# Top-k attention: layer norm and row copy on ScalarE, division on GpSimd, reciprocals one step later

## The edit

Four pieces of the top-k phase move. The normalised rows `xn` are made by ScalarE (a scale and a bias for each row) in place of VectorE, and GpSimd makes the bias, minus mean times reciprocal deviation, in two small operations (`nmr`). ScalarE copies a sequence's rows out of PSUM (`orow`); VectorE takes the reciprocals from that copy one unit later than before, and GpSimd does the division, which VectorE did. The maximum times minus the scale (`nmx`) goes from GpSimd to ScalarE. TensorE may write `r_ps` again after ScalarE's copy, where it waited for the division. The other phases keep their code.

```diff
+        nmr = sb("nmr", [T, G]) if topk else None
+        orow = sb("orow", [T, 2, H, VM]) if topk else None
...
-        def sequence_hooks(u, first, units):
+        def sequence_hooks(u, first, units, later=0):
-            c = lagged(u, NU + LO, first, units)
+            c = lagged(u, NU + LO + later, first, units)
...
             def rstd_of(g):
                 pool.wait_ge(s_var, g + 1)
+                if topk:
+                    after(pool, s_xn, g)
                 nc.gpsimd.tensor_tensor(rstd[:, :], vareps[:, :], r.neg_half[:, :], ALU.pow).then_inc(s_rstd, 1)
-
-            def scale_maximum(i, u):
-                n = NS * i + u
-                after(pool, s_exp, n - 1)
-                after_alone(pool, s_top, n + 1)
-                nc.gpsimd.tensor_scalar(nmx[:, u % 2, :], top[:, u % 2, :, 0], -SCALE, None, ALU.mult
-                                        ).then_inc(s_dif, 1)
+                if topk:
+                    pool.wait_ge(s_rstd, g + 1)
+                    nc.gpsimd.tensor_tensor(nmr[:, :], mv[:, :, 0], rstd[:, :], ALU.mult).then_inc(s_nmr, 1)
+                    after_alone(pool, s_nmr, 2 * g + 1)
+                    nc.gpsimd.tensor_scalar(nmr[:, :], nmr[:, :], -1.0, None, ALU.mult).then_inc(s_nmr, 1)
...
+            def divide_rows(i, b):
+                m = G * i + b
+                if b % G == 0:
+                    after(pool, s_onps, i)
+                pool.wait_ge(s_rden, m + 1)
+                nc.gpsimd.tensor_tensor(on[:, b % G, :].rearrange("p (h d) -> p h d", d=D), orow[:, b % 2, :, 0:D],
+                                        rden[:, b % 2, :].rearrange("p (h a) -> p h a", a=1).broadcast_to([T, H, D]),
+                                        ALU.mult).then_inc(s_norm, 1)
...
             def body(i, par, first, units, pre, ln):
-                for u in range(NS if units else 1):
-                    if topk and units:
-                        scale_maximum(i, u)
-                    c = lagged(u, 1, first, units)
+                for u in range(NS if units else PGT + 1):
+                    c = lagged(u, 1, first, units) if units or u == 0 else None
                     if topk and c is not None:
                         pick(i, c)
+                    b = sequence_hooks(u, first, units, 1) if topk else None
+                    if b is not None:
+                        divide_rows(i, b)
...
+            def ln_apply(g, bs=range(G)):
+                if bs[0] == 0:
+                    after(act, s_xT, g)
+                    act.wait_ge(s_nmr, 2 * g + 2)
+                for b in bs:
+                    last = nc.scalar.activation(xn[:, b:b + 1, :], r.x[:, bass.ds(G * g + b, 1), :], ACT.Identity,
+                                                scale=rstd[:, b:b + 1], bias=nmr[:, b:b + 1])
+                if bs[-1] == G - 1:
+                    last.then_inc(s_xn, 1)
+
+            def rows_out(i, b):
+                m = G * i + b
+                after(act, s_norm, m - 1)
+                act.wait_ge(s_otr, m + 1)
+                nc.scalar.copy(orow[:, b % 2], r_ps[:, :].rearrange("p (h c) -> p h c", c=32)[:, :, 0:VM]
+                               ).then_inc(s_rows, 1)
...
                     if units and topk:
                         n = NS * i + u
+                        act.wait_ge(s_top, n + 1)
+                        nc.scalar.activation(nmx[:, u % 2, :], top[:, u % 2, :, 0], ACT.Copy, scale=-SCALE
+                                             ).then_inc(s_dif, 1)
                         after(act, s_probT, n - 3)
                         act.wait_ge(s_cut, n + 1)
                         act.wait_ge(s_dif, n + 1)
...
+                    b = sequence_hooks(u, first, units) if topk else None
+                    if b is not None:
+                        rows_out(i, b)
+                    if topk and ln and u in APPLY:
+                        ln_apply(i + 2, [b for b in range(G) if APPLY[b] == u])
...
+            def reciprocals(i, b):
+                m = G * i + b
+                after(dve, s_norm, m - 1)
+                dve.wait_ge(s_rows, m + 1)
+                nc.vector.reciprocal(rden[:, b % 2, :], orow[:, b % 2, :, D]).then_inc(s_rden, 1)
...
-                    if ln and u in APPLY:
+                    if ln and u in APPLY and not topk:
                         ln_apply(i + 2, [b for b in range(G) if APPLY[b] == u])
-                    b = sequence_hooks(u, first, units)
-                    if b is not None:
+                    b = sequence_hooks(u, first, units, 1 if topk else 0)
+                    if b is not None and topk:
+                        reciprocals(i, b)
+                    elif b is not None:
                         normalise(i, b)
...
-                after(pe, s_norm, m)
+                after(pe, s_rows if topk else s_norm, m)
                 for g in range(NU):
                     last = nc.tensor.transpose(r_ps[:, g * T:(g + 1) * T], oT[:, b % 2, g * T:(g + 1) * T],
                                                r.ident[:, :])
...
-                        after(pe, s_norm, G * i + (1 if window else 2) if units else G * i)
+                        after(pe, s_rows if topk else s_norm,
+                              G * i + (1 if window else 2) if units else G * i)
```

More of the change, by code:

```diff
@@ L393, in attention_phase @@
         s_mask = sem("mask")
+        s_nmr, s_rows = sem("nmr"), sem("rows")
         s_oT, s_otr, s_rden, s_norm = sem("oT"), sem("otr"), sem("rden"), sem("norm")
@@ L609, in prologue @@
             def prologue():
+                if topk:
+                    ln_apply(0)
                 modulate(0)
@@ L613, in prologue @@
                 values_out(0, 0)
+                if topk:
+                    ln_apply(1)
             def body(i, par, first, units, pre, ln):
@@ L707, in ln_variance @@
                 after_alone(dve, s_stats, g + 1)
+                if topk:
+                    after_alone(dve, s_nmr, 2 * g)
                 for b in range(G):
@@ L811, in prologue @@
                 ln_variance(0)
-                ln_apply(0)
+                if not topk:
+                    ln_apply(0)
                 low_keys(0)
@@ L816, in prologue @@
                 ln_variance(1)
-                ln_apply(1)
+                if not topk:
+                    ln_apply(1)
                 for w in range(NV):
```

## The program it belongs to

```python
def _ln(x):
    m = x32.mean(-1, keepdims=True)
    v = jnp.mean((x32 - m) ** 2, axis=-1, keepdims=True)
    return (x32 - m) * jax.lax.rsqrt(v + EPS)

def _topk_cross_attn(h, ctx, w_q, b_q, w_kv, b_kv, w_co, b_co):
    q = (h @ w_q + b_q).reshape(B, L, H, D)              # H = 16, D = 8
    kv = (ctx @ w_kv + b_kv).reshape(B, Lc, 2, H, D)     # Lc = 77
    scores = jnp.einsum('bqhd,bkhd->bhqk', q, k) / jnp.sqrt(D)
    top_s, top_i = jax.lax.top_k(scores, TOPK)           # TOPK = 16
    attn = jax.nn.softmax(top_s, axis=-1)
    vg = jnp.take_along_axis(v, top_i)
    o = jnp.einsum('bhqk,bhqkd->bqhd', attn, vg).reshape(B, L, C)
    return o @ w_co + b_co
```

## Where the time went without the edit

| | before |
|---|---|
| median of three executions | 3612.17 us (3602.59 to 3619.89) |
| the profiled execution's own time | 3625.12 us |
| its span | 3623.3 us |
| PE busy | 3124.1 us (86%) |
| VectorE (DVE) busy | 2815.1 us (78%) |
| ScalarE (ACT) busy | 2170.7 us (60%) |
| GpSimd (POOL) busy | 1200.7 us (33%) |

### Its profile

The page is one execution under the profiler, slowest core; times in us unless marked ns, Lnnn a source line. Parts: engine busy times, 40 slices in busy tenths (PEclk is TensorE's granted clock), DMA queues, the critical chain, the costliest instruction groups (busy, mean ns, idle before and its releaser), DMA issues. The chain is left out here.

```text
span 3623.3 us, 94656 instructions
## 1 busy us (share of the span) xinstructions
PE 3124.1 (86%) x32127; PEld 2081.4 (57%) x32127; DVE 2815.1 (78%) x12664; ACT 2170.7 (60%) x5124; POOL 1200.7 (33%) x1534
## 2 busy tenths in 40 slices
PE   2999967777777769889999997889999998879999
PEld 2445534444444437656666665556666665558887
DVE  5677759999999978678887666968887765966665
ACT  1566645555555647557776565637776665646665
POOL 2000026666666656521112112531112211531221
PEclk9999978888889879989999898989999999979999
DMA  5000000000000000034444340024444431000000
GB/s 130 12 13 13 13 9 8 8 8 8 6 9 8 7 2 1 19 98 106 106 105 105 89 100 6 1 76 107 106 108 100 102 94 41 1 23 10 13 13 16
DMA packets 135427, 162.89 MB, mean 45 GB/s; under 512 B 40742, under 2 KB 85414, under 8 KB 134566
## 3 DMA queue, kind: packets, MB, share of 16 engines
q1 hardware_dynamic: 114182, 121.62, 13.5%
q0 software_dynamic: 12160, 26.04, 3.1%
q10 hardware_dynamic: 8608, 9.18, 1.0%
HBM read 13.81 MB, written 4.19 MB: 5 GB/s over the span
## 5 line engine op out<-in xcount | busy, mean ns | idle before, releaser
L1253 ACT ACTIVATE attn_pT<-attn_t 128x512 f32<-128x512 f32 (+1 forms) x1024 | 555.6, 596 | 333.9 <-PE attn_t L1510 333.8
L1370 DVE TENSOR_REDUCE attn_mx<-attn_s 128x4 f32<-128x512 f32 (+1 forms) x1024 | 549.7, 579 | 155.7 <-PE attn_s L1495 154.7
L636 ACT ACTIVATE topk_prob<-topk_s,topk_nmx 128x77 f32<-128x77 f32 x1024 | 248.3, 326 | 318.6 <-POOL topk_nmx L532 212.5
L1495 PEld LDWEIGHTS attn_s<-packed_keys,packed_queries 32*128 32x128 f32 x4096 | 280.7, 192 | 164.2 <-DVE attn_mx L1370 95.4
L1168 POOL DMA_DIRECT2D packed_queries<-attn_om x256 | 142.7, 558 | 655.7 <-ACT attn_om L1246 651.7
L1495 PE MATMUL attn_s<-packed_keys,packed_queries 32*128 32x128 f32 (+1 forms) x4096 | 346.0, 290 | 13.1 <-DVE attn_mx L1370 7.1
L1535 PE MATMUL attn_o<-attn_pT,attn_vp 128*18 128x128 f32 (+1 forms) x8192 | 331.0, 280 | 0.0
L538 POOL TENSOR_SCALAR topk_mask<-topk_work 128x308 f32<-128x308 f32 x256 | 252.9, 988 | 225.3 <-DVE topk_work L779 223.3
L927 PE MATMUL topk_t<-ident,topk_prob 128*77 128x128 f32 x1024 | 188.0, 314 | 136.7 <-POOL topk_prob L542 136.3
L1510 PE MATMUL attn_t<-packed_queries,packed_keys 32*128 32x128 f32 (+1 forms) x4096 | 302.8, 266 | 0.0
L927 PEld LDWEIGHTS topk_t<-ident,topk_prob 128*77 128x77 f32 x1024 | 140.8, 172 | 247.5 <-issue 141.1
(11 more groups left out here) (311 smaller groups left out, 7835.7 us busy)
## 6 DMA issues: line engine op xcount, KB each, us to landing
packed_queries<-attn_qT SPq DMA_DIRECT2D x720, 64.0 KB, 2.2
packed_keys<-attn_kT SPq DMA_DIRECT2D x384, 64.0 KB, 2.1
packed_queries<-attn_om POOLq DMA_DIRECT2D x256, 64.0 KB, 2.4
packed_queries<-zero_rows SPq DMA_DIRECT2D x120, 128.0 KB, 2.7
packed_keys<-attn_kT SPq DMA_DIRECT2D x384, 39.0 KB, 2.2
kbd<-window_kT SPq DMA_DIRECT2D x512, 8.0 KB
kbd<-topk_kT SPq DMA_DIRECT2D x512, 4.8 KB
weights<-in_weights ACTq DMA_DIRECT2D x1, 3524.5 KB, 14.5
```

What stands on the lines that cost most here:

```text
L636: last = nc.scalar.activation(prob[:, u % 4, h * keys:(h + 1) * keys], s_ps[:, u % 2, h * keys:(h + 1) * keys], ACT.Exp, scale=SCALE, bias ...
L1253: nc.scalar.activation(pT[0:keys, c % 2, h, :], t_ps[0:keys, h, :], ACT.Exp, scale=SCALE).then_inc(s_exp, 1)
L1370: nc.vector.tensor_reduce(mx[:, (c // 2) % 2, 2 * k + h, :], sc, AX.X, ALU.max).then_inc(s_max, 1)
L1495: last = nc.tensor.matmul(s_ps[:, h, k * KW:(k + 1) * KW], r.qp[32 * j:32 * j + 32, buf, k, b * T:(b + 1) * T], r.kp[32 * j:32 * j + 32, b ...
```

## Forecast, written ahead of the run

VectorE was taken to bound the top-k phase. Layer norm 16 us, reciprocals and division 16, and idle time made about 38, less 2 for crowded units and phase ends: 36 of 3612, so 3576 us, between 3560 and 3596.

## On the chip

Run time stayed within half a per cent, down by 0.25%.

| | before | after |
|---|---|---|
| median of 15 executions | 3603.66 us (3597.08 to 3619.89) | 3596.54 us (3590.35 to 3602.34) |
| ratio to before | | 0.9975, 95% interval 0.9963 to 0.9987 |
| top-k phase in the profiled execution | 849.0 us | 835.3 us |

The change takes 5 to 13 us off, where 36 were forecast. The phase is measured from the end of the last addition to the rows in the window phase to the end of its own last one. The spans of the two profiled executions are not compared: the code behind the phase is the same in both, and took 2281.6 us in the one, at a mean granted clock of 0.950, and 2260.9 in the other, at 0.959.

A forecast was written before the change was run, and what follows sets the result against it.

The forecast's parts named there:

- The sum: Top-k phase: 16 us for layer norm, 16 for division, plus idle time, about 38, less 2, makes 36 us of 3612.
- The prices of 0.25 us for a layer-norm operation and 0.5 for reciprocals and division: VectorE, top-k units: 64 layer-norm operations save 16 us; about half of 0.51 us for reciprocals and division saves 16 more.
- The idle time of 2.4 and 3.3 us: VectorE's idle time ahead of the two groups of 64 operations leaving it, 2.4 and 3.3 us, should go too.
- the first one: Top-k phase, 600 to 700 us: VectorE, busy 98.35 of 100 us, bounds it; work leaving it comes off one for one.
- GpSimd was taken to stay below VectorE: GpSimd, top-k phase: loses 256 small operations, gains 64 divisions, stays below VectorE, so added work costs nothing.
- The strongest rival to the forecast: ScalarE's late exponentials delay scores and VectorE 1 us in five of 16 units: 80 us less 36, 3656 us; slower 0.06.
- ScalarE's price: ScalarE, top-k phase: 128 added operations of up to 0.41 us, 52 us; with 256 tiny ones, share at most 80%.

## Review

### Why the prediction was wrong

- **The main cause.** Moving the layer norm, the row copy and the division off VectorE made the kernel 0.25% faster (ratio 0.9975, 0.9963 to 0.9987; 3603.66 to 3596.54 us) and not 1%, because in two of the 16 units of each group, numbers 5 and 9, TensorE sets the length wherever it runs at 1.2 GHz: in unit 9 in 14 of 15 groups, in unit 5 in half of them. In unit 9 TensorE has its longest list ahead of the next scores, and the granted clock over it is 0.50 to 0.59: up to 4.6 us from its first transposes to the end of the scores, against 2.5 us in the one group where the clock stayed at 1.00. VectorE lost about 0.8 us of work there and gained a wait. With five matmuls per group, whose results nobody reads, put into TensorE's idle time and nothing else changed, the clock was 1.00 through unit 5 of all 16 groups and unit 9 of 15, unit 9 fell from 4.22 to 2.82 us, unit 5 from 3.75 to 3.00, VectorE's wait for scores between 560 and 1310 us from 31.6 us in total to 1.3, and the kernel from 3596.54 to 3562.93 us.
- **The sum was nearly right for VectorE.** The forecast was 36 us. With the same unread matmuls in the kernel before (3590.07 us) and in the changed one (3562.93 us), so that TensorE limits neither, the change is worth 27 us (uncertain by about 10, by the interval of the former run), and 31 of the top-k phase in the profiled executions. The prices of 0.25 us for a layer-norm operation and 0.5 for reciprocals and division, read from the lengths of units, hold in the units that VectorE sets: unit 11 3.05 to 2.76 us, unit 15 3.05 to 2.82, unit 13 3.32 to 2.88 with 0.11 back in unit 14, to which the reciprocals went. The idle time of 2.4 and 3.3 us that the forecast added to these shows in small part at most: with the unread matmuls in both, the stretch from the first unit to the last is 33.9 us shorter, where the two prices make 32, and the ends of the phase are 2.8 us longer.
- **The step that failed** is the first one: a stretch in which VectorE is busy for 98.35 of 100 us, so what leaves it comes off the end one for one. A mean over two groups of 16 units hides that VectorE was already waiting, or nearly so, in two of them. The kernel before had the sign of it: at 1008.43 us VectorE waits 0.44 us for scores, behind a unit 9 of 4.17 us that held 3.6 us of its own work. Above that work, units 5 and 9 took 0.84 us in a group before and 2.15 after; 1.31 us in 16 groups is 21 us, nearly all of the 22 by which the phase fell short of the forecast (13.7 us shorter in the profiled executions, not 36). The Trainium skill, in "Perfetto Trace Analysis", section "Identifying the Most-Contended Engine", says to find the engine with the highest occupancy and to optimise it first. This case agrees for 14 of the 16 units and not for the other two.
- **GpSimd was taken to stay below VectorE, and so to cost nothing.** Its share did fall (66.06 to 65.29 us in 100), but the order counted: the division (0.40 us) and two small operations (0.20 and 0.24) came to stand beside the power (1.03) ahead of one mask, whose product was ready 0.29 us ahead of unit 9 in most groups and not 0.75. TensorE began its slow list 0.14 us ahead of the unit and not 0.47. With the power and its followers one unit later the product was back at 0.76 and unit 9 fell from 4.22 to 3.74 us; the kernel took 3582.24 us (ratio to before 0.9924, 0.9895 to 0.9953). Its four executions range from 3572 us at a mean granted clock of 0.948 to 3603 at 0.930, and in the profiled one, the slowest, the phase was no shorter (837.4 us against 835.3), so what the lateness alone cost the kernel is not settled.
- **The list counted as well as the clock.** With four transposes moved out of TensorE's unit 9 into the next unit and the projection and last transposes one later, unit 9 fell to 3.30 us and the kernel to 3569.41 us. At a clock of 0.50 the unit took about 3.7 us and not 4.55, and in five groups in place of one the clock stayed at 1.00 and the unit took 2.82.
- **The strongest rival to the forecast was exponentials late on ScalarE.** That did not come: 177.9 of the 197.2 us that ScalarE idles ahead of them end with VectorE, and with the unread matmuls, which leave ScalarE's work as it is, VectorE's wait for scores was down to 1.3 us. Scores did come late and VectorE did wait, by another road, and not for long enough to make the kernel slower. ScalarE's price was near: the layer norm took 0.50 us an operation and the row copy 0.29, where up to 0.41 was read for each, 50.4 us together for 52.
- **The clock.** In one group of the changed kernel the clock fell to 0.50 behind a stretch in which TensorE idled for 1.35 us, and stayed at 1.00 when 0.68 us of the same stretch was filled; once down, it stayed at 0.50 while TensorE worked off its list, 4.58 us without a gap. The Trainium skill, in "TensorE: Matmul & The Clock Gate", Part 1, says that the throttled state is the default and that activity releases it; the fill agrees, since more work on TensorE ahead of the list made the same list faster, while the list's own work did not raise the clock before its end. Another group kept 1.00 across the same idle stretch, and why is not shown here.
- **Left open.** The layer norm's own share. With the layer norm alone put back on VectorE the kernel took 3588.20 us, where the whole change took 3596.54; with the unread matmuls as well it took 3562.51, where the change with these took 3562.93. Yet the phase was 6 to 8 us longer in the traces of both. The untouched code behind the phase took between 2252 and 2282 us in the profiled executions, a spread wider than that share; the longest had a mean granted clock of 0.950 there, the three shortest 0.961 to 0.964. Nor do these runs show why the medians of the change differ by 7 us where the phases of its two profiled executions differ by 13.7.

### What to carry to other kernels

Before work is taken off an engine that looks full, lay out one period of the schedule, unit by unit, and compare the length of each unit with the engine's own work in it: a small wait at the end of the longest units, 0.44 us here, is a sign that another engine may set them next. Where that engine is TensorE, look at the granted clock in just those units; filling its idle time, or moving a hook to a neighbouring unit, can be worth more than the work taken away (34 and 27 us here, against 7 for the change). When small operations are moved to an engine with room, look at the unit in which they land, since two of them ahead of one hand-over count although the mean share falls.

### What the runs showed of the hardware

Five added matmuls of 154 columns in a group of about 50 us made the kernel 0.9% faster (3596.54 to 3562.93 us). In the changed kernel the four transposes of masked probabilities in unit 9 took 1.11 us with the clock at 0.50 and 0.63 at 1.00, the scores 1.23 and 0.68. There TensorE idled for 0.9 to 1.5 us ahead of its list for unit 9 in every group, and the granted clock over the list was 0.50 to 0.59 in 14 of 15 groups and 1.00 in one; in nine it was 0.50 throughout, through 4.6 us in which TensorE was busy all the time.
